# First attention of a two-layer kernel: the value product moved behind the sum over keys, ScalarE's work reordered, the search's sums moved to another bank

## Chip, cores and metric

The kernel runs on one core of one Trainium2 chip, as one program. The metric is the device time of one execution in microseconds (us), as the median of several executions.

## The reference, cut to what matters

Two transformer-like layers run over `x` of 2 batches x 2048 tokens x 256 channels. The change lies in the first layer's attention, a linear attention with 16 heads of 16 channels:

```python
h = _layernorm(x, axis=-1) * (1 + ca) + sa            # ca, sa: one row of 256 for each batch
q, k, v = h @ Wqkv                                    # split in three, by heads
gates = sigmoid(h @ Wg + bg)
q = elu(q * gates) + 1.0
k = elu(k * gates) + 1.0
kv = einsum('bhnd,bhne->bhde', k, v)                  # sum over all tokens of the batch
out = einsum('bhnd,bhde->bhne', q, kv)
out = out / (einsum('bhnd,bhd->bhn', q, k.sum(axis=2)) + 1e-08)
x = x + ga * (out @ Wp + bp)
```

Behind it come a mixture of eight experts (each expert takes the top 513 tokens of a batch by router probability), a second, causal attention, and a second set of experts with one expert for each token. All arithmetic of the first attention is float32.

## The kernel before

Tokens lie in tiles of 128. Four tiles form a group of 512 tokens; there are 4 groups (`GB`) in each of the two batches (`B`). The 256 channels are two halves of 128 (`K`), called half 0 and half 1 below. Every engine has its own hand-written instruction list, in which order is fixed; semaphores join the lists.

The first attention runs for each batch in two stages. The **key pass** loops over the 4 groups `i` and, within each, over the halves `c` (this is where the change is). The **output pass** (`for s in range(SLOTS)`, 24 slots) then multiplies the queries by the summed `kv_ext` (L1810), divides, projects, and normalises again for the experts.

In one step (group, half) of the key pass the engines do this:

- TensorE: the gate product (two matmuls of 512 columns, L1766, bank 4), the query and key products (L1766, banks 2 and 3); four transposes of the previous step's keys (`turn_k`, L1741, bank 6); the values of two of the group's four tiles (four matmuls of 256 columns, L1781, bank 5); in half 1 the eight transposes of the next group's normalised rows (`turn`, L1681, banks 0 and 1); and the previous step's sum of keys times values (`add_kv`, four matmuls of 130 columns, L1748, bank 7, where two columns of ones give the sum of keys).
- ScalarE: tanh for the gate (L769), the copy of the turned keys to `k_tok` (L761), the copy of the values to `v_tok` (L773), the exponential (L775), and in half 1, last, `modulate` (L739), which makes the next group's `hT` from banks 0 and 1.
- VectorE: two gated products `uqk` (L1177), `min(u, 0)` into `mqk` (L1179), then in half 0 the next group's statistics (`ln_stats`) and in half 1 its normalised rows `xn` (`ln_apply`, L1026), then `kT` and `qT` (L1195, L1196).
- GpSimd: one small power for each group gives `rstd` (L592).

A float32 matmul of the program appears in the trace as two records. `add_kv` of a step needs `v_tok` and `k_tok`; TensorE's next gate product needs `hT`. At the end of a key pass the last keys are turned, copied and summed, VectorE masks the sum into `kv_ext` (L1213, L1214), and the output pass starts.

In the second batch, VectorE and TensorE also run, between these, a search for the 513th largest probability of each expert in the first batch: 15 rounds, two in each step. A round is a sum over partitions on TensorE (`sum_counts`, L1690, a bfloat16 matmul into the first columns of bank 0), a test of the sum (`take_digit`, L1050), and a new comparison (`next_round`, L1056 to L1062 and three counts at L1034). `sum_counts` stands behind the gate product and behind the key product in TensorE's list, so these wait for VectorE's counts. Because the search uses bank 0, `turn` in the second batch waits for `took_made`.

```python
act.wait_ge(v_ready, K * g + c + 1)
nc.scalar.activation(v_tok[...], bank[5][...], ACT.Copy).then_inc(v_made, 1)
act.wait_ge(min_made, K * g + c + 1)
nc.scalar.activation(mqk[:], mqk[:], ACT.Exp).then_inc(exp_made, 1)
```

## Time and profile before

| | |
|---|---|
| median of 3 runs | 1394.26 us (1393.94 to 1397.81) |
| the profiled execution | 1395.16 us, its span 1393.4 us |
| TensorE matmuls busy | 1280.0 us (92% of the span) |
| VectorE, ScalarE, GpSimd busy | 840.6, 597.0, 401.5 us |
| mean granted TensorE clock | 0.954 |
| key pass of the first batch | 12.50 to 102.19 us |
| key pass of the second batch | 163.02 to 255.42 us |

A row of the timeline has a start in us, a length in us, the engine, the line and operation, what is written from what, the shapes and a count; in brackets stands the idle time of the engine before it and what ended it. `PE` is TensorE's matmul stream and `PEld` its weight loads, `DVE` is VectorE, `ACT` ScalarE, `POOL` GpSimd. The length of a row of several matmuls reaches to the modelled end of the last one, so the pace is better read from the start of one row to the start of the next.

### The profile page before, as it was taken

Reading aid. Unit: us, or ns where it says so; the run is one execution under the profiler, and the core shown is the slowest. Engines: PE = TensorE matmul, PEld = TensorE weight load, DVE = VectorE, ACT = ScalarE, POOL = GpSimd, SP = SyncE. Lnnn points to the kernel's source line nnn. Section 1 sums busy time; section 2 is a strip of 40 time slices with the busy share of each in tenths; the row PEclk is TensorE's granted clock in tenths of the full one; section 3 lists DMA queues with packets and bytes.
Section 4 is the critical chain, followed back from the end, with each engine's and each line's share of the span. In section 5 each row is a group of like instructions: output and inputs, shape, how many; then the busy total and the mean of one; then the engine's idle time right before and its main releaser. Section 6 shows DMA issues by size and latency. Waiting matters only on the chain.

```text
span 1393.4 us, 23976 instructions
## 1 busy us (share of the span) xinstructions
PE 1280.0 (92%) x7884; PEld 1064.6 (76%) x7885; DVE 840.6 (60%) x2524; ACT 597.0 (43%) x1366; POOL 401.5 (29%) x322
## 2 busy tenths in 40 slices
PE   7989889878999999999998999999973599999996
PEld 4557545668999999999995566666662599999995
DVE  5467387876787767666654277777668433333332
ACT  3332223236777977877862333222210323322231
POOL 1000000012665655655543011111001133333332
PEclk9999799988999999999999999999986799999998
DMA  7001300024544544543644100000005666555650
GB/s 253 0 0 61 124 1 1 31 88 129 134 119 115 134 118 117 137 130 99 178 106 145 53 16 31 31 31 30 31 16 179 233 186 186 172 172 180 186 156 7
DMA packets 84211, 143.42 MB, mean 103 GB/s; under 512 B 13648, under 2 KB 69568, under 8 KB 77984
## 3 DMA queue, kind: packets, MB, share of 16 engines
q1 hardware_dynamic: 63328, 115.95, 23.9%
q0 software_dynamic: 20800, 26.44, 10.7%
q8 instruction: 43, 0.70, 0.2%
q14 instruction: 40, 0.33, 0.1%
HBM read 112.79 MB, written 30.49 MB: 103 GB/s over the span
## 4 chain that ended last, share of the span: by engine, by line
PE 70%; issue 23%; DVE 3%; ACT 2%; POOL 1%; DMA 1%; POOLq 0%; DVEq 0%; SPq 0%; ACTq 0%
PE bank L1938 13%; PE bank L1885 13%; PE bank L2133 10%; PE bank L2156 10%; PE bank L1994 6%; PE bank L2088 2%; PE bank L2003 2%; PE bank L2010 2%; PE bank L2092 2%; PE bank L1998 2%; PE bank L1868 1%; PE bank L1876 1%; PE bank L2054 1%; PE bank L2094 1%; PE bank L2064 1%
## 5 line engine op out<-in xcount | busy, mean ns | idle before, releaser
L592 POOL TENSOR_TENSOR rstd<-var_eps,half 128x4 f32<-128x4 f32 x48 | 57.2, 1191 | 564.1 <-DVE var_eps L1017 564.1
L655 POOL DMA_INDIRECT acc_dram<-y_out,put_tok x80 | 141.0, 1762 | 165.4 <-DVE y_out L1321 153.5
L1364 DVE TENSOR_TENSOR hid_lo<-hid,hid_hi 128x258 fp32r<-128x258 f32 (+1 forms) x256 | 109.3, 427 | 129.2 <-ACT hid L843 127.2
L925 ACT ACTIVATE o_midT<-bank,o_b 128x128 f32<-128x128 f32 x312 | 85.2, 382 | 203.0 <-DVE o_b L1616 189.4
L839 ACT ACTIVATE hid_hi<-bank,b_now 128x258 fp32r<-128x258 f32 (+1 forms) x256 | 123.5, 482 | 90.2 <-PE bank L1938 87.0
L1938 PE MATMUL bank<-pT_hi,w_hi 128*128 128x256 f32 (+1 forms) x512 | 150.7, 294 | 4.0 <-DVE pT_lo L1293 2.4
L1885 PE MATMUL bank<-hid_hi,w_hi 128*128 128x256 f32 (+1 forms) x512 | 147.3, 288 | 0.0
L2133 PE MATMUL bank<-oT,w_now 128*128 128x128 f32 x1248 | 147.0, 277 | 0.0
L1938 PE MATMUL bank<-pT_hi,w_lo 128*128 128x256 f32 (+1 forms) x512 | 146.0, 285 | 0.0
L1938 PE MATMUL bank<-pT_lo,w_hi 128*128 128x256 f32 (+1 forms) x512 | 145.6, 284 | 0.0
L1885 PE MATMUL bank<-hid_lo,w_hi 128*128 128x256 f32 (+1 forms) x512 | 144.7, 283 | 0.0
L1885 PE MATMUL bank<-hid_hi,w_lo 128*128 128x256 f32 (+1 forms) x512 | 144.5, 282 | 0.0
L2133 PEld LDWEIGHTS bank<-oT,w_now 128*128 128x128 f32 x1248 | 143.9, 194 | 0.1
L2156 PE MATMUL bank<-e_w,o_midT 128*128 x624 | 141.0, 379 | 0.0
L2156 PEld LDWEIGHTS bank<-e_w,o_midT 128*128 128x128 f32 x624 | 115.8, 191 | 14.0
L843 ACT ACTIVATE hid<-bank,b_now 128x258 f32<-128x258 f32 (+1 forms) x256 | 122.7, 479 | 0.0
L713 POOL DMA_INDIRECT y_dram<-o_out,slot_to x39 | 61.9, 1587 | 182.2 <-DVE o_out L1647 176.8
L645 POOL DMA_INDIRECT picked<-norm_dram,pick_tok x80 | 97.3, 1217 | 37.6 <-issue 23.5
L1938 PEld LDWEIGHTS bank<-pT_hi,w_hi 128*128 128x128 f32 x512 | 98.2, 192 | 5.0 <-DVE pT_lo L1293 2.5
L1938 PEld LDWEIGHTS bank<-pT_lo,w_hi 128*128 128x128 f32 x512 | 98.3, 192 | 0.0
L1938 PEld LDWEIGHTS bank<-pT_hi,w_lo 128*128 128x128 f32 x512 | 97.7, 191 | 0.0
L1885 PEld LDWEIGHTS bank<-hid_hi,w_hi 128*128 128x128 f32 x512 | 96.7, 189 | 0.2
(288 smaller groups left out, 2529.1 us busy)
## 6 DMA issues: line engine op xcount, KB each, us to landing
w_now<-ew_in SPq DMA_DIRECT2D x39, 1024.0 KB, 6.4
w_raw<-L_ffn_w_in SPq DMA_DIRECT2D x32, 1024.0 KB, 5.1
e_w<-ew_in SPq DMA_DIRECT2D x8, 1024.0 KB, 10.3
feat_dram<-feat_n SPq DMA_DIRECT2D x8, 514.0 KB, 3.3
norm_dram<-xn SPq DMA_DIRECT2D x8, 512.0 KB, 3.0
acc_dram<-X SPq DMA_DIRECT2D x8, 512.0 KB, 4.1
y_dram<-X SPq DMA_DIRECT2D x8, 512.0 KB, 3.0
X<-L_attn_x_in SPq DMA_DIRECT2D x1, 2048.0 KB, 17.6
```

The costliest lines, as they stand in the source:

```text
L645: nc.gpsimd.indirect_dma_start(out=picked[0:n, q % 2, j], out_offset=None, in_=norm_dram[q // (RUNS // B)], in_offset=rows_at(pick_tok, q, ...
L655: nc.gpsimd.indirect_dma_start(out=acc_dram, out_offset=rows_at(put_tok, q, j), in_=y_out[0:n, q % 2, j], in_offset=None, bounds_check=B * ...
L713: nc.gpsimd.indirect_dma_start(out=out, out_offset=bass.IndirectOffsetOnAxis(ap=slot_to[:, n:n + 1], axis=0), in_=o_out[:, n % 2], in_offs ...
L839: nc.scalar.activation(hid_hi[:, m, 0:n], bank[2 + m % 3][:, 0:n], ACT.Gelu, bias=b_now[:, v, m:m + 1]).then_inc(hid_hi_made, 1)
L843: nc.scalar.activation(hid[:, m % 4, 0:n], bank[2 + m % 3][:, 0:n], ACT.Gelu, bias=b_now[:, v, m:m + 1]).then_inc(hid_made, 1)
L925: nc.scalar.activation(o_midT[:, u, m], bank[1 + m // 2][:, (m % 2) * P:(m % 2 + 1) * P], ACT.Relu, bias=o_b1[:, u, m:m + 1]).then_inc(o_m ...
L1364: nc.vector.tensor_tensor(hid_lo[:, m, 0:n], hid[:, m % 4, 0:n], hid_hi[:, m, 0:n].bitcast(f32), ALU.subtract).then_inc(hid_lo_made, 1)
L1885: last = nc.tensor.matmul(bank[6 + c][:, 0:n], w[:, v, 1, at_c], h[:, m, 0:n], start=m == 0 and a == 0, stop=m == M - 1 and a == 2)
L1938: here = nc.tensor.matmul(bank[2 + m % 3][:, 0:n], w[:, v, 0, k * F + m * P:k * F + (m + 1) * P], p[:, r, k, 0:n], start=k == 0 and a == 0 ...
L1994: last = nc.tensor.matmul(bank[2 + i % 2][:], a_w1[:, a, k, m * P:(m + 1) * P], aT[:, k], start=k == 0, stop=k == K - 1)
L2133: last = nc.tensor.matmul(bank[1 + m // 2][:, (m % 2) * P:(m % 2 + 1) * P], w1_now[:, a, k, m * P:(m + 1) * P], oT1[:, u, k], start=k == 0 ...
L2156: last = nc.tensor.matmul(bank[5 + u][:, 0:C], o_midT[:, u, m], e_w2[:, bass.ds(e, 1), m].rearrange("p e c -> p (e c)"), start=m == 0, sto ...
```

## The change

**The value product.** The sum over tokens of key times value is linear in the value, and the value is a linear map of the normalised row: with `xn` the normalised row, `v = (xn * (1 + ca) + sa) @ Wv`. The kernel after sums `xn` times key over the batch (`add_kx`, eight matmuls of 128 columns for each step, where `add_kv` had four of 130), and applies `(1 + ca)` and `Wv` once at the end of the batch. The part with `sa` is a constant row of values (`shift_kv`), worked out from `shift_wide` at the start of the batch and multiplied by the sum of keys. That sum comes from an accumulating output of VectorE's `kT` instruction (`k_parts`). The value matmuls of each step, `v_tok` and its copy are gone. The zeroing matmul of bank 7 covers 512 columns in place of 260.

**ScalarE's list.** `min(u, 0)` on VectorE becomes `Relu(-u)` on ScalarE, with `scale=-1.0` in the exponential. The next group's `xn` is written by ScalarE (four instructions, `scale=rstd`, `bias=less_mean`) where VectorE wrote it; VectorE makes `less_mean` at the start of half 1. In half 1 ScalarE's order is now tanh, `xn`, the copy of the turned keys, `modulate`, `Relu`, `Exp`.

**TensorE's list and the search.** `turn_k` stands behind the query product in half 0 and behind the key product in half 1, ahead of the search's sum. The search's sums and transpose go to bank 5, columns 256 and up, and `turn` no longer waits for `took_made`. Two semaphores of constants are merged into one; the waits on it stay where they were.

```diff
@@ -119,7 +120,10 @@
         kT = sb("kT", [P, 2, GN], on=l0)
         qT = sb("qT", [P, K, N], on=l0)
         k_tok = sb("k_tok", [P, 2, GT, P], on=l0)
-        v_tok = sb("v_tok", [P, 2, GT, K, P + 2], on=l0)
+        kxT = sb("kxT", [P, K, C], on=l0)
+        shift_wide = sb("shift_wide", [P, K, P], on=l0)
+        shift_kv = sb("shift_kv", [P, K, P], on=l0)
+        k_parts, k_sum = sb("k_parts", [P, K, GB], on=l0), sb("k_sum", [P, K], on=l0)
...
-                        if c or i:
-                            turned_k(g - 1 + c, 1 - c)
-                        act.wait_ge(v_ready, K * g + c + 1)
-                        nc.scalar.activation(v_tok[:, u, 2 * c:2 * c + 2, :, 0:P], bank[5][:].rearrange("p (a k c) -> p a k c", a=2, k=K), ACT.Copy).then_inc(v_made, 1)
+                        if not c and i:
+                            turned_k(g - 1, 1)
+                        if c and i < GB - 1:
+                            act.wait_ge(shift_made, (GB - 1) * b + i + 1)
+                            for j in range(GT):
+                                nc.scalar.activation(xn[:, 1 - u, j], X[:, (g + 1) * GT + j], ACT.Identity, scale=rstd[:, j:j + 1],
+                                                     bias=less_mean[:, j:j + 1]).then_inc(xn_made, 1)
+                        if c:
+                            turned_k(g, 0)
+                        if c and i < GB - 1:
+                            modulate(b, 0, 0, 2 * GB * b + i + 1, 1 - u)
+                        act.wait_ge(u_made, 2 * (K * g + c + 1))
+                        nc.scalar.activation(mqk[:], uqk[:], ACT.Relu, scale=-1.0).then_inc(min_made, 1)
                         act.wait_ge(min_made, K * g + c + 1)
-                        nc.scalar.activation(mqk[:], mqk[:], ACT.Exp).then_inc(exp_made, 1)
+                        nc.scalar.activation(mqk[:], mqk[:], ACT.Exp, scale=-1.0).then_inc(exp_made, 1)
                         if b == 0 and c == 0 and i in ROWS_AT:
                             copy_rows(0, i - ROWS_AT[0])
-                    if i < GB - 1:
-                        modulate(b, 0, 0, 2 * GB * b + i + 1, 1 - u)
                 turned_k(GB * (b + 1) - 1, 1)
+                act.wait_ge(kv_added, b + 1)
+                for k in range(K):
+                    nc.scalar.activation(kxT[:, k], bank[7][:, k * C:(k + 1) * C], ACT.Copy, scale=mod_col[:, 0, 1, k, b:b + 1]).then_inc(kx_made, 1)
                 if b == 0:
                     act.wait_ge(mod_step, 4)
                 for s in range(SLOTS):
...
                     nc.vector.tensor_scalar(gate_bias[:], gate_bias[:], 0.5, None, ALU.mult).then_inc(w_scaled, 1)
                     nc.vector.tensor_scalar(wqkv[:, :, 0:2 * C], wqkv[:, :, 0:2 * C], 0.5, None, ALU.mult).then_inc(w_scaled, 1)
+                nc.vector.tensor_copy(shift_wide[:], mod_col[:, 0, 0, :, b:b + 1].to_broadcast([P, K, P])).then_inc(kvx_made, 1)
+                mask = head_mask[:].rearrange("p (o c) -> p o c", o=1).to_broadcast([P, K, P])
+                from_bank = bank[5][:, 0:K * P].rearrange("p (k c) -> p k c", k=K)
+                dve.wait_ge(kx_ready, 2 * b + 1)
+                nc.vector.tensor_tensor(shift_kv[:], from_bank, mask, ALU.mult).then_inc(kvx_made, 1)
                 for i in range(GB):
                     g, u = GB * b + i, i % 2
                     for c in range(K):
                         h = 2 * (K * i + c)
+                        if c and i < GB - 1:
+                            dve.wait_ge(rstd_made, n + i + 2)
+                            nc.vector.scalar_tensor_tensor(less_mean[:], mean[:], -1.0, rstd[:], ALU.mult, ALU.mult).then_inc(shift_made, 1)
+                            dve.wait_ge(shift_made, (GB - 1) * b + i + 1)
                         if b and h == 0:
-                            open_search(0, bank[0][:, 0:P])
+                            open_search(0, bank[5][:, C:C + P])
                         elif b:
-                            take_digit(0, h - 1, bank[0][:, 0:3])
+                            take_digit(0, h - 1, bank[5][:, C + P:C + P + 3])
                             next_round(0, h - 1)
                         dve.wait_ge(th_made, K * g + c + 1)
                         dve.wait_ge(qk_ready, K * g + c + 1)
                         for a in range(2):
                             nc.vector.scalar_tensor_tensor(uqk[:, a], th[:], 1.0, bank[2 + a][:], ALU.add, ALU.mult).then_inc(u_made, 1)
                         dve.wait_ge(u_made, 2 * (K * g + c + 1))
-                        nc.vector.tensor_scalar(mqk[:], uqk[:], 0.0, None, ALU.min).then_inc(min_made, 1)
                         if b:
-                            take_digit(0, h, bank[0][:, 0:3])
+                            take_digit(0, h, bank[5][:, C + P:C + P + 3])
 
                         if i < GB - 1 and c == 0:
                             if b == 0 and i < 2:
                                 dve.wait_ge(x_loaded[i + 1], 16)
                             ln_stats(tiles_of(g + 1), n + i + 1)
-                        elif i < GB - 1:
-                            ln_apply(tiles_of(g + 1), [xn[:, 1 - u, j] for j in range(GT)], n + i + 1)
                         if b == 0 and i == GB - 1 and c == 1:
                             copy_columns(0, 2, 4, 1, bank[0])
                         if b:
                             next_round(0, h)
                         dve.wait_ge(exp_made, K * g + c + 1)
 
-                        nc.vector.scalar_tensor_tensor(kT[:, c], uqk[:, 1], 0.0, mqk[:, 1], ALU.max, ALU.add).then_inc(qkp_made, 1)
...
                         if b and c == 0:
                             add_output_bias(g)
                 n += GB
-                dve.wait_ge(kv_added, b + 1)
+                nc.vector.tensor_reduce(k_sum[:], k_parts[:], AX.X, ALU.add).then_inc(kvx_made, 1)
+                dve.wait_ge(kvx_made, KV_STEPS * b + 3)
                 for c in range(K):
-                    kv = bank[7][:, c * (P + 2):(c + 1) * (P + 2)]
-                    nc.vector.tensor_tensor(kv_ext[:, c, 0:P], kv[:, 0:P], head_mask[:], ALU.mult).then_inc(kvx_made, 1)
-                    nc.vector.tensor_scalar(kv_ext[:, c, P:P + HC], head_of[:], kv[:, P:P + 1], None, ALU.mult).then_inc(kvx_made, 1)
+                    nc.vector.tensor_scalar(kv_ext[:, c, P:P + HC], head_of[:], k_sum[:, c:c + 1], None, ALU.mult).then_inc(kvx_made, 1)
+                    nc.vector.tensor_scalar(shift_kv[:, c], shift_kv[:, c], k_sum[:, c:c + 1], None, ALU.mult).then_inc(kvx_made, 1)
+                dve.wait_ge(kx_ready, 2 * (b + 1))
+                nc.vector.tensor_tensor(kv_ext[:, :, 0:P], from_bank, mask, ALU.mult).then_inc(kvx_made, 1)
+                dve.wait_ge(kvx_made, KV_STEPS * b + 8)
+                nc.vector.tensor_tensor(kv_ext[:, :, 0:P], kv_ext[:, :, 0:P], shift_kv[:], ALU.add).then_inc(kvx_made, 1)
                 dve.wait_ge(bias_added, GB * (b + 1))
                 for s in range(SLOTS):
                     if s < TB:
@@ -1730,7 +1755,7 @@
                     turn(n, 0)
                     pe.wait_ge(mod_step, 2)
                     pe.wait_ge(w_loaded, 48)
-                nc.tensor.matmul(bank[7][:, 0:K * (P + 2)], zeros[0:1, :], wg[0:1].rearrange("p k c -> p (k c)")[:, 0:K * (P + 2)], start=True, stop=True, skip_group_check=True)
...
 
-                def add_kv(g, c, u, end):
+                def add_kx(g, c, u, end):
                     pe.wait_ge(kt_made, K * g + c + 1)
-                    pe.wait_ge(v_made, K * (g + 1))
-                    for j in range(GT):
-                        last = nc.tensor.matmul(bank[7][:, c * (P + 2):(c + 1) * (P + 2)], k_tok[:, c, j], v_tok[:, u, j, c],
-                                                start=False, stop=j == GT - 1, skip_group_check=True)
+                    for k in range(K):
+                        for j in range(GT):
+                            last = nc.tensor.matmul(bank[7][:, k * C + c * P:k * C + (c + 1) * P], xn[:, u, j, k * P:(k + 1) * P], k_tok[:, c, j],
+                                                    start=False, stop=j == GT - 1, skip_group_check=True)
                     if end:
                         last.then_inc(kv_added, 1)
 
+                pe.wait_ge(kvx_made, KV_STEPS * b + 1)
+                for c in range(K):
+                    for k in range(K):
+                        last = nc.tensor.matmul(bank[5][:, c * P:(c + 1) * P], shift_wide[:, k], wqkv[:, k, 2 * C + c * P:2 * C + (c + 1) * P],
+                                                start=k == 0, stop=k == K - 1)
+                last.then_inc(kx_ready, 1)
                 for i in range(GB):
                     g, u = GB * b + i, i % 2
                     pe.wait_ge(hT_made, K * (n + i + 1))
...
+                                    turn_prob(0, bank[5][:, C:C + P])
                                 else:
-                                    sum_counts(0, p - 1, bank[0][:, 0:3])
-
-                        if c or i:
-                            turn_k(g - 1 + c, 1 - c)
-                        wait(pe, v_made, K * g + c)
-                        for j in (2 * c, 2 * c + 1):
-                            for k in range(K):
-                                last = nc.tensor.matmul(bank[5][:, (j % 2) * C:(j % 2 + 1) * C], hT[:, u, k, j * P:(j + 1) * P],
-                                                        wqkv[:, k, 2 * C:3 * C], start=k == 0, stop=k == K - 1)
-                        last.then_inc(v_ready, 1)
+                                    sum_counts(0, p - 1, bank[5][:, C + P:C + P + 3])
+
                         if b == 0 and c == 0 and i in ROWS_AT:
                             if i == ROWS_AT[0]:
                                 pe.wait_ge(mod_loaded[1], 16)
...
                             pe.wait_ge(row_copied, 2 * (i - ROWS_AT[0]) + 2)
                         if c and i < GB - 1:
-                            if b:
-                                pe.wait_ge(took_made, 2 * (K * i + c) + 1)
                             turn(n + i + 1, 1 - u)
                         if c or i:
-                            add_kv(g - 1 + c, 1 - c, u if c else 1 - u, False)
+                            add_kx(g - 1 + c, 1 - c, u if c else 1 - u, False)
                 turn_k(g, 1)
-                add_kv(g, 1, u, True)
+                add_kx(g, 1, u, True)
                 n += GB
-                pe.wait_ge(kvx_made, 2 * K * (b + 1))
+                pe.wait_ge(kvx_made, KV_STEPS * b + 3)
+                for c in range(K):
+                    for k in range(K):
+                        pe.wait_ge(kx_made, K * b + k + 1)
+                        last = nc.tensor.matmul(bank[5][:, c * P:(c + 1) * P], kxT[:, k, c * P:(c + 1) * P], wqkv[:, k, 2 * C + c * P:2 * C + (c + 1) * P],
+                                                start=k == 0, stop=k == K - 1)
+                last.then_inc(kx_ready, 1)
+                pe.wait_ge(kvx_made, KV_STEPS * (b + 1))
                 pe.wait_ge(row_step, 6 + 2 * B)
                 for s in range(SLOTS):
```

## Rows read from the trace of the kernel before

**Rows 1.** Windows: both key passes; busy us of engines, granted clock, DMA share, GB/s

```profile
12.50:102.19 89.69, 84.64 (x316) 49.79 (x315) 47.52 (x105) 31.50 (x45) 3.79 (x3) 1.00 0.18 61
163.02:255.42 92.40, 81.97 (x306) 47.19 (x307) 64.99 (x264) 28.28 (x40) 3.02 (x3) 0.93 0.06 21
```

**Rows 2.** Groups of the first key pass; busy us, mean ns, idle before

```profile
L1781 PE MATMUL bank<-wqkv,hT 128*128 128x256 f32 x64 | 15.1, 380 | 0.0
...
L1748 PE MATMUL bank<-v_tok,k_tok 128*128 128x130 f32 x64 | 8.7, 279 | 1.5 <-ACT v_tok L773 0.8 <-ACT k_tok L761 0.7
L775 ACT ACTIVATE mqk<-mqk 128x1024 f32<-128x1024 f32 x8 | 8.4, 1050 | 0.0
...
L1179 DVE TENSOR_SCALAR mqk<-uqk 128x1024 f32<-128x1024 f32 x8 | 5.6, 694 | 0.3
...
L1026 DVE TENSOR_SCALAR xn<-X,mean,rstd 128x256 f32<-128x256 f32 x12 | 4.1, 407 | 0.0
```

**Rows 3.** Timeline, TensorE, first key pass, group 1

```profile
44.50 1.06 PE L1748 MATMUL bank<-v_tok,k_tok 128*128 128x130 f32 x8
45.39 1.88 PE L1766 MATMUL bank<-hT,wg 128*128 128x512 f32 x4
47.11 3.60 PE L1766 MATMUL bank<-hT,wqkv 128*128 128x512 f32 x8
50.55 0.60 PE L1741 MATMUL bank<-ident,kT 128*128 128x128 f32 x4
50.98 1.89 PE L1781 MATMUL bank<-wqkv,hT 128*128 128x256 f32 x8
53.33 1.65 PE L1681 MATMUL bank<-ident,xn 128*128 128x128 f32 x8 [0.46 <-DVE xn L1026]
54.81 1.06 PE L1748 MATMUL bank<-v_tok,k_tok 128*128 128x130 f32 x8
56.07 1.98 PE L1766 MATMUL bank<-hT,wg 128*128 128x512 f32 x4 [0.20 <-ACT hT L739]
```

**Rows 4.** Timeline, TensorE, second key pass, around the search's sums

```profile
174.81 0.17 PE L1690 MATMUL bank<-count,same_e 128*128 128x3 bf16 x1
...
180.83 0.18 PE L1690 MATMUL bank<-count,same_e 128*128 128x3 bf16 x1 [2.30 <-DVE count_out L1034]
180.87 5.38 PE L1766 MATMUL bank<-hT,wqkv 128*128 128x512 f32 x8
...
203.03 0.18 PE L1690 MATMUL bank<-count,same_e 128*128 128x3 bf16 x1 [1.02 <-DVE count_out L1034]
...
223.95 0.18 PE L1690 MATMUL bank<-count,same_e 128*128 128x3 bf16 x1 [1.01 <-DVE count_out L1034]
```

**Rows 5.** Timeline, VectorE, second key pass, group 1

```profile
197.29 1.28 DVE L1177 SCALAR_TENSOR_TENSOR uqk<-th,bank 128x512 f32<-128x512 f32 x2 [1.77 <-PE bank L1766]
...
204.22 1.23 DVE L989 TENSOR_TENSOR X<-X,bp_ga 128x1024 f32<-128x1024 f32 x1
```

**Rows 6.** Timeline, all engines, end of the second key pass

```profile
251.24 0.69 DVE L1195 SCALAR_TENSOR_TENSOR kT<-uqk,mqk 128x512 f32<-128x512 f32 x1
...
251.99 0.66 PE L1741 MATMUL bank<-ident,kT 128*128 128x128 f32 x4 [0.45 <-DVE kT L1195]
...
253.33 1.16 PE L1748 MATMUL bank<-v_tok,k_tok 128*128 128x130 f32 x8 [0.69 <-ACT k_tok L761]
254.60 0.29 DVE L1213 TENSOR_TENSOR kv_ext<-bank,head_mask 128x128 f32<-128x128 f32 x1 [2.07 <-PE bank L1748]
...
255.42 0.73 PE L1810 MATMUL bank<-kv_ext,qT 128*128 128x136 f32 x4 [0.93 <-DVE kv_ext L1214]
...
257.71 0.38 ACT L787 ACTIVATE oT<-bank 128x256 f32<-128x256 f32 x1 [4.44 <-PE bank L1825]
```

**Rows 7.** Windows: two stretches with short work of TensorE

```profile
182.00:184.00 2.00, 2.00 (x4) 0.72 (x3) 1.85 (x7) 0.00 (x0) 0.00 (x0) 0.55 0.00 0
272.00:274.00 2.00, 0.80 (x3) 0.41 (x3) 2.00 (x6) 0.97 (x3) 0.00 (x0) 1.00 0.00 0
```

More of the change, by code:

```diff
@@ L86, in program @@
         rstd = sb("rstd", [P, GT])
+        less_mean = sb("less_mean", [P, GT])
         logit = sb("logit", [P, T, E])
@@ L374, in program @@
         HOTS = 5 * G
+        KV_STEPS = 9
         SLOTS1 = HOTS + 19
@@ L1732, in _ @@
                     pe.wait_ge(w_loaded, 48)
[L1733 removed]
+                nc.tensor.matmul(bank[7][:], zeros[0:1, :], wg[0:1].rearrange("p k c -> p (k c)"), start=True, stop=True, skip_group_check=True)
                 if b:
@@ L1768, in _ @@
                                 last.then_inc(gate_ready if what == 0 else qk_ready, 1)
+                            if what == 1 + c and (c or i):
+                                turn_k(g - 1 + c, 1 - c)
                             if b and what != 1:
```

55 lines of the change are left out of this document (28 added, 27 removed).

## Prediction

> **What bounds the kernel now.** I read the page first: TensorE is busy for 92% of the span, VectorE for 60%, ScalarE for 43%. That is a mean over stages, so I asked for the windows of the two key passes, which hold nearly all of the change [rows 1]. In the first, TensorE is busy 84.6 of 89.7 us and VectorE 47.5: the stage is as long as TensorE's list. In the second, VectorE is busy 65.0 of 92.4 us, TensorE 82.0 at a granted clock of 0.93: there the two hand over to each other. Then I read the timelines of one group in each pass, for the pace of each kind of matmul and for what ends each idle time [rows 3 to 5], and the end of a pass, where every engine waits in turn [rows 6].
>
> **Paces.** From start to start, a 512-column record takes 0.43 us (1.72 us for four), so one of 256 columns 0.215; a transpose of keys 0.108 (0.43 for four); a record of `add_kv` 0.111 (0.89 for eight) [rows 3]. The length of a row overstates these.
>
> **First key pass, step by step.** Each step loses the value product, 8 records or 1.72 us. It gains 16 records in `add_kx` for the 8 of `add_kv`: 1.78 for 0.89 us. In half 0 the net is 1.72 - 0.89 = 0.83 us saved. Half 1 takes 10.68 us before (45.39 to 56.07) [rows 3]. Its products, 5.16, transposes of keys, 0.43, eight transposes of rows at the free pace, 0.87, and `add_kx`, 1.78, make 8.24, if TensorE never waits: 2.44 saved. Of these, 0.83 is the net of the products, 0.61 is that today each transpose of `turn` waits for one of VectorE's rows (1.48 us in place of 0.87), and the rest is the waits for `xn` and `hT`.
>
> Does it never wait? I count from the end of the key product of half 0. VectorE needs 1.5 us for `uqk` and 2.2 for the statistics; ScalarE runs `Relu` and `Exp` meanwhile, so `kT` and `qT` end at 5.1; `rstd` is there at 5.3, so `less_mean` ends at 5.5, and ScalarE's four `xn` at 7.1 to 7.6. TensorE passes `add_kx`, 1.78, and the three products, 5.16, and the transposes of keys at 7.4. So `turn` waits at most 0.2 us. Four `xn` on ScalarE are not in the trace: 0.38 us each by the nearest row of that size, 0.53 by half of the exponential's 1.05 for 1024 columns, as bounds [rows 2, 6]; I take 0.38. `hT` is ready 1.4 us behind `turn`, and `add_kx` covers 1.78. In half 1 the exponential now stands behind `modulate` and `Relu`: it ends 4.8 us after the key product, `kT` at 5.6, and TensorE asks for it at 6.5, behind the next gate and query products. That is 0.9 us of cover; a slower `Relu` eats it.
>
> The sum of this pass: start, +1.0 (the zeroing over 512 columns and 8 records of `shift_kv`; 1.1 us at the fast pace, twice that while the clock is slow, and 0.3 of it stands in an idle gap); group 0, -1.5 (half 0 loses 1.72, but its first exponential still waits for the table of the function, and half 1 then waits for it); groups 1 and 2, -3.3 each; group 3, half 0, -0.8; the end, +2.7. Together -5.2 us.
>
> **The end of a pass.** Before, 4.18 us lie between the start of the last `kT` and the first product of the output pass: 0.75 to the transposes, 1.34 to `add_kv`, 1.27 to VectorE's mask, 0.82 for the mask [rows 6]. After: 0.75 and 1.34; `add_kx` with its latency 1.78 + 0.38; two scaled copies `kxT`, 0.38 each, overlapping, 0.7 with the hand-over; 8 records and latency, 1.3; mask and add over 256 columns, 0.41 each by the nearest row of that size, 0.9 with their waits [rows 2, 6]. That is 7.2, so +3.0. `Relu` in place of `min` adds up to 0.36 to the last exponential (1.05 against 0.69) [rows 2], but the copy of the values no longer stands ahead of it. I take +2.7 in the first batch, where VectorE's bias additions stand in the old path, and +3.1 in the second. Bounds: +2 if the copies and the last two operations overlap, +4.5 if each hand-over costs another 0.3.
>
> **Second key pass.** The loop is: counts of the search, `sum_counts`, query and key product, `uqk`, statistics, next counts. Between the key product of half 0 and the next sum VectorE has `uqk`, `min`, the test, statistics and a round: 203.03 against 197.29 for the start of `uqk` is 5.7 us [rows 4, 5]. Without `min` (0.61 in the queue) it is 5.4 counted from the product. Then 3.44 of products, 0.43 of turned keys, 0.6 of waiting for the next counts (today the bias addition starts 6.9 us behind `uqk` and takes 1.2 [rows 5]; less `min`, with `less_mean`, a test and a round behind it, that makes 9.9 from the product), 0.87 `turn`, 1.78 `add_kx`, 1.72 gate, 3.44, 0.43 and 0.1 of sums: 18.2 us for a group, against 223.95 - 203.03 = 20.9 [rows 4]. So -2.7 for each of groups 1 and 2. VectorE's own work falls by `min` and `xn` (5.6 + 4.1 us over the pass [rows 2]); `xn` no longer stands between its counts. Group 0 keeps a slow-clock stretch and goes from 22.2 (174.81 to the key product's end at 197.0 [rows 4, 5]) to 19.3, -2.9; group 3 saves 0.9; the start costs 0.6 (`shift_kv` lies behind `modulate`, the clock rises at about the same moment); the end +3.1. That is -5.5.
>
> **The clock.** TensorE idles 2.30 us ahead of the sum at 180.83, and the eight products behind it take 5.38 us in place of 3.60, at a granted clock of 0.55, that is mostly at 1.2 and not 2.4 GHz: +1.8 us [rows 3, 4, 7]. At 272 to 274, with 0.80 busy of 2 us at granted 1.00, the stretch behind it is slower too; gaps of 1.0 us at 203.03 cost nothing [rows 4, 7]. The change widens that gap to about 1.9 us in groups 1 and 2, as TensorE reaches it sooner. That lies between a gap that did nothing and one that cost 1.8. I take 1.4 for the two together, bounds 0 and 3.6. In group 0 the gap grows from 2.3 to 3.7, with the same fall as before, I take it. The pass: -4.1 us.
>
> What stands outside costs nothing: the merged semaphore of constants has the same waits, no DMA is added or moved, and the experts' weights wait for nothing that changes. What the two passes gain moves everything behind them, as they are in series with it.
>
> **Weighed against the notes.** The `Relu` is the place where a rule speaks against the change: VectorE does 1024 columns of `min` in 0.69 us, ScalarE an exponential of the same shape in 1.05 [rows 2]. The Trainium skill, "ScalarE: Activation LUTs", section "Rules for kernel authors", says to put relu, max and min on VectorE and not on ScalarE. By that, with the exponential on the path of all 16 steps, the sum would be 16 x 0.36 = 5.8 us worse; by the rows it is on the path in three or four of them. The trace agrees with the direction.
>
> **Sum.** -5.2 - 4.1 = -9.3 against the profiled execution's 1395.2: 1385.9. It lies 0.9 above the median of the runs shown, so on the median's scale about 1385.
>
> **Rivals.** *Part of it, chance 0.17.* The clock falls in the widened gaps of every group, and at the ends of passes, where TensorE's pieces are now further apart: three to four more falls than I took, at 1.8 each, 1388 to 1392. For it: 180.83. Against it: the end of the first pass has TensorE busy little and keeps 1.00 [rows 1]. The Trainium skill, "TensorE: Matmul & The Clock Gate", Part 1, has the gate fall to 1.2 GHz after idleness; this trace shows that at 182 us. *No change, 0.07.* In the second pass the search's chain bounds all, and the time that TensorE frees turns into waiting: then its gain is only the end's loss, +3, and with -5.2 the time is 1392. Against it: `xn` (1.4 us) and `min` leave just that chain. *The exponential is late, slower than before, 0.04.* ScalarE is in order, so in half 1 `Exp` waits for `xn`, `modulate` and `Relu`. Its price is the excess over the 0.9 us of cover, in 14 steps. To reach 1398.5, 13 us must be lost against my sum, 0.9 a step, so the exponential has to end 1.8 us later than I have it. ScalarE's work of a group is then some 10 us of 16, which speaks against it. *More, 0.1.* No fall of the clock and group 0 losing its own: 1378 to 1381. *The forecast, 0.62,* 1381 to 1389.
>
> Range: 1380 to 1391. About 0.3%, 4.2 us, is what a measurement here can tell from no change, so faster means under 1390.1: the forecast, more, and most of the partial case, 0.84; within, 0.12; slower, 0.04.
>
> **What will show it.** The first pass is 84 to 85 us, no row of 256-column value products, `turn` in about 0.9 us with no wait for `xn` of over 0.3. A group of the second pass is about 18 us from sum to sum. The end is 7 us from `kT` to the output pass. The gap ahead of the second sum is about 2 us; granted clock in the second pass stays near 0.93. Wrong would be: `turn` waiting for ScalarE, the keys' transposes waiting for `kT` in half 0, or a granted clock under 0.9.

## The result, and the profile after

The changed kernel takes 1388.6 us in the median of seven runs (1386.17 to 1392.13), the kernel before, run beside it, 1396.34: ratio 0.9949, interval 0.9932 to 0.9966. That is 7.7 us less, where 9.3 were forecast. The profiled execution is the slowest of the seven: 1392.13 us, span 1390.4 (before 1393.4). So the change was run again unaltered: 1387.78 us, ratio 0.9942 [0.9926, 0.9958], profiled span 1387.6. Where a term differs between these two profiles, both numbers stand below. A profile shows one execution, and the medians are over several: no profile of the change shows the whole 7.7 us.

The windows of both key passes of the changed kernel, and of four stretches in them (columns as in [rows 1]):

```profile
12.95:103.75 90.80, 83.35 (x332) 51.13 (x331) 40.34 (x100) 41.62 (x59) 3.85 (x3) 0.93 0.18 60
164.35:250.13 85.78, 74.28 (x322) 45.27 (x323) 58.44 (x259) 39.27 (x54) 3.02 (x3) 0.93 0.06 21
96.00:98.00 2.00, 1.71 (x8) 1.71 (x9) 1.96 (x6) 0.24 (x1) 0.00 (x0) 0.50 0.03 8
...
98.00:100.00 2.00, 2.00 (x10) 1.78 (x9) 0.29 (x2) 0.00 (x0) 0.00 (x0) 0.50 0.00 0
...
181.00:183.00 2.00, 2.00 (x3) 0.67 (x2) 1.83 (x8) 0.95 (x2) 0.00 (x0) 0.50 0.00 0
...
246.00:248.00 2.00, 1.34 (x7) 1.08 (x6) 0.00 (x0) 0.84 (x2) 0.00 (x0) 0.50 0.00 0
```

The first pass is not shorter but 1.1 us longer than in [rows 1], with its clock down from 1.00 to 0.93; the second is 6.6 us shorter. Both ends (96 to 100, 246 to 248) run at granted 0.50, which is 1.2 GHz. The groups of the first pass that answer to [rows 2]:

```profile
L1773 PE MATMUL bank<-k_tok,xn 128*128 128x128 f32 x128 | 19.1, 312 | 1.4 <-ACT k_tok L766 1.4
...
L787 ACT ACTIVATE mqk<-uqk 128x1024 f32<-128x1024 f32 x8 | 8.5, 1058 | 14.5 <-DVE uqk L1201 14.5
L789 ACT ACTIVATE mqk<-mqk 128x1024 f32<-128x1024 f32 x8 | 8.5, 1057 | 0.2
...
L780 ACT ACTIVATE xn<-X,less_mean,rstd 128x256 f32<-128x256 f32 x12 | 6.2, 589 | 1.0 <-DVE less_mean L1191 1.0
```

`Relu` costs ScalarE just what `Exp` does, and `xn` 589 ns a row where VectorE took 407 [rows 2]. The timeline of TensorE: group 0 and group 1 of the first pass, its end, and the second pass at the search's sums and at its end. It answers to [rows 3, 4, 6].

```profile
28.93 0.66 PE L1766 MATMUL bank<-ident,kT 128*128 128x128 f32 x4 [0.49 <-DVE kT L1216]
30.36 0.33 PE L1706 MATMUL bank<-ident,xn 128*128 128x128 f32 x1 [0.78 <-ACT xn L780]
...
32.44 3.29 PE L1773 MATMUL bank<-k_tok,xn 128*128 128x128 f32 x16
...
46.68 1.88 PE L1797 MATMUL bank<-hT,wg 128*128 128x512 f32 x4
48.40 3.60 PE L1797 MATMUL bank<-hT,wqkv 128*128 128x512 f32 x8
51.83 0.60 PE L1766 MATMUL bank<-ident,kT 128*128 128x128 f32 x4
52.27 1.04 PE L1706 MATMUL bank<-ident,xn 128*128 128x128 f32 x8
53.14 2.03 PE L1773 MATMUL bank<-k_tok,xn 128*128 128x128 f32 x16
55.01 1.45 PE L1797 MATMUL bank<-hT,wg 128*128 128x512 f32 x3
...
88.46 0.60 PE L1766 MATMUL bank<-ident,kT 128*128 128x128 f32 x4
...
94.49 1.12 PE L1766 MATMUL bank<-ident,kT 128*128 128x128 f32 x4 [2.69 <-DVE kT L1216]
96.29 3.78 PE L1773 MATMUL bank<-k_tok,xn 128*128 128x128 f32 x16 [0.69 <-ACT k_tok L766]
100.73 2.04 PE L1831 MATMUL bank<-wqkv,kxT 128*128 128x128 f32 x8 [0.66 <-ACT kxT L795]
103.75 1.50 PE L1841 MATMUL bank<-kv_ext,qT 128*128 128x136 f32 x5 [0.97 <-DVE kv_ext L1239]
...
179.53 0.18 PE L1715 MATMUL bank<-count,same_e 128*128 128x3 bf16 x1 [3.42 <-DVE count_out L1049]
179.57 5.37 PE L1797 MATMUL bank<-hT,wqkv 128*128 128x512 f32 x8
...
199.07 0.18 PE L1715 MATMUL bank<-count,same_e 128*128 128x3 bf16 x1 [1.63 <-DVE count_out L1049]
...
217.24 0.18 PE L1715 MATMUL bank<-count,same_e 128*128 128x3 bf16 x1 [1.64 <-DVE count_out L1049]
...
243.49 2.96 PE L1773 MATMUL bank<-k_tok,xn 128*128 128x128 f32 x16 [0.69 <-ACT k_tok L766]
247.11 2.04 PE L1831 MATMUL bank<-wqkv,kxT 128*128 128x128 f32 x8 [0.66 <-ACT kxT L795]
```

See four things. In group 1, `turn` runs in 0.87 us (52.27 to 53.14) with no wait, and half 1 takes 8.33 us (46.68 to 55.01). At the end of the first pass TensorE idles 2.69 us for `kT`, and the 16 records of `add_kx` behind it, a row of 2.03 us in group 1, are a row of 3.78. In the second pass no fall of the clock follows the waits of 1.63 and 1.64 us for the counts, while 3.42 us at 179.53 are followed by eight products in 5.37 us, as in [rows 4]. And its end is slow as well. What delayed `kT` in the first pass is read from VectorE's timeline:

```profile
87.90 2.36 DVE L1004 TENSOR_TENSOR X<-X,bp_ga 128x1024 f32<-128x1024 f32 x2
90.18 1.27 DVE L1201 SCALAR_TENSOR_TENSOR uqk<-th,bank 128x512 f32<-128x512 f32 x2
...
93.73 0.69 DVE L1216 SCALAR_TENSOR_TENSOR kT<-uqk,mqk 128x512 f32<-128x512 f32 x1 [1.88 <-ACT mqk L789]
```

TensorE's key product was done at 88.46, but VectorE was busy until 90.18 with work that it does once in the batch, the bias additions last: `uqk` starts 1.7 us late. (The run with the minimum in the first pass alone, below, shows that `Relu` has a part in this.) The same stretch of the kernel before, TensorE's timeline:

```profile
94.19 1.89 PE L1781 MATMUL bank<-wqkv,hT 128*128 128x256 f32 x8
...
98.51 0.66 PE L1741 MATMUL bank<-ident,kT 128*128 128x128 f32 x4 [0.52 <-DVE kT L1195]
99.85 1.16 PE L1748 MATMUL bank<-v_tok,k_tok 128*128 128x130 f32 x8 [0.69 <-ACT k_tok L761]
102.19 1.08 PE L1810 MATMUL bank<-kv_ext,qT 128*128 128x136 f32 x7 [1.18 <-DVE kv_ext L1214]
```

There the value product (94.19) stands in the wait, of which 0.52 us is left, and the clock stayed up.

### The profile page after: what moved, and what is told of

Its sections match the earlier page's. It is cut to its first block, busy times and chain, and to the rows that moved or that the text cites. A ratio compares the mean times of both kernels' runs of the same rounds, so it can differ in the third digit from the quotient of the medians.

```text
span 1390.4 us, 24056 instructions
## 1 busy us (share of the span) xinstructions
PE 1274.8 (92%) x7916; PEld 1070.2 (77%) x7917; DVE 827.1 (59%) x2516; ACT 618.1 (44%) x1394; POOL 401.1 (29%) x321
## 4 chain that ended last, share of the span: by engine, by line
PE 70%; issue 23%; DVE 3%; ACT 2%; POOL 1%; DMA 1%; POOLq 0%; DVEq 0%; SPq 0%; ACTq 0%
PE bank L1969 13%; PE bank L1916 13%; PE bank L2164 10%; PE bank L2187 10%; PE bank L2025 6%; PE bank L2119 2%; PE bank L2034 2%; PE bank L2041 2%; PE bank L2029 2%; PE bank L2123 2%; PE bank L1899 1%; PE bank L1907 1%; PE bank L2085 1%; PE bank L2125 1%; PE bank L2095 1%
## 5 line engine op out<-in xcount | busy, mean ns | idle before, releaser
L1916 PEld LDWEIGHTS bank<-hid_lo,w_hi 128*128 128x128 f32 x512 | 97.1, 190 | 0.0
```

Source lines behind the costliest of these rows:

```text
L1916: last = nc.tensor.matmul(bank[6 + c][:, 0:n], w[:, v, 1, at_c], h[:, m, 0:n], start=m == 0 and a == 0, stop=m == M - 1 and a == 2)
```

## The experiments

All ratios are to the kernel before, run on the same chip beside them. Pass lengths are from one profile each (before 89.7 and 92.4 us; the change 90.8 and 85.8; its repeat 87.9 and 86.6). The kernel before was not equally fast beside all of them: its median was 1396.1 to 1396.3 us beside the change, the repeat, the value product's move alone, the bias additions later and the filled ends, and 1394.5 beside the others. Between the two groups, compare ratios and not times.

**The change again, unaltered.**

> The changed kernel once more, unaltered, for a second profile beside the three below. In the first profile the end of the first key pass, from the end of the last key product to the output pass, took 15.3 us, where before it took 8.4. If that is a matter of the order of VectorE's work, it is 14 to 16 us here too; if it was chance of the clock alone, it is 9 to 12. The time: 0.993 to 0.997 of the kernel before.

0.9942 [0.9926, 0.9958]. The second profile has the same wait of 2.69 us at the end of the first pass, but its clock falls a piece later and rises a piece sooner: 13.5 us from the last key product's end to the output pass, against 15.3 (88.46 to 103.75), and 8.4 before.

**The value product's move alone**, with the places of `turn_k` and of the search's sums that belong to the change: minimum and rows back on VectorE, the modulation behind the exponential.

```diff
-                        nc.scalar.activation(mqk[:], uqk[:], ACT.Relu, scale=-1.0).then_inc(min_made, 1)
+                        nc.vector.tensor_scalar(mqk[:], uqk[:], 0.0, None, ALU.min).then_inc(min_made, 1)
...
-                                nc.scalar.activation(xn[:, 1 - u, j], X[:, (g + 1) * GT + j], ACT.Identity, scale=rstd[:, j:j + 1],
+                            ln_apply(tiles_of(g + 1), [xn[:, 1 - u, j] for j in range(GT)], n + i + 1)
```

> Only the value product's move (and the search's sums in bank 5 and the keys' transposes further ahead): min is back on VectorE, the normalised rows are back on VectorE, and ScalarE's modulation is behind the exponential again. By the prediction's terms the first key pass keeps most of its gain, as it is as long as TensorE's list (a half 1 of 8.8 to 9.5 us), and the second pass has VectorE's longer chain between the search's counts: a group of 19.5 to 20.5 us in place of 18.2. Time 1390 to 1394. Rival: the rearrangement is worth nothing, and the time is that of the changed kernel, 1386 to 1390. Second rival: the value product is worth nothing by itself and the time is that of the kernel before.

1408.22 us, 1.0094 [1.0079, 1.0110]: 12 us slower than before, outside the expectation and both of its rivals. Passes 94.3 and 101.3 us. TensorE in group 1 of its first pass:

```profile
51.20 0.60 PE L1758 MATMUL bank<-ident,kT 128*128 128x128 f32 x4
53.98 2.21 PE L1698 MATMUL bank<-ident,xn 128*128 128x128 f32 x8 [2.18 <-DVE xn L1034]
55.98 2.93 PE L1765 MATMUL bank<-k_tok,xn 128*128 128x128 f32 x16
58.75 1.88 PE L1789 MATMUL bank<-hT,wg 128*128 128x512 f32 x4
```

TensorE waits 2.18 us for VectorE's rows, which stand behind `uqk` and `min`. The value product's 1.72 us used to lie just there; 2.18 less 1.72 is the 0.46 of [rows 3]. Behind it the clock falls, in groups 1 and 2: the transposes and `add_kx` take 4.77 us (53.98 to 58.75). In group 0, behind an even longer wait of 2.31 us, the clock held and they took 3.36. Half 1 of group 1 is 12.7 us, against 10.68 before. The shorter list of products buys nothing until its cover is replaced.

**The order alone**: the kernel before, with its value product, but with `Relu` and the rows on ScalarE and the modulation ahead.

> The kernel before with ScalarE's part of the change alone: Relu and the next group's rows on ScalarE, modulation ahead of Relu and exponential; the value product, its copy and its sum stay in every step, and the search stays in bank 0. Theory: TensorE's list is as long as before in the first pass, so only the waits for rows and hT go (about 1.5 us in each of three halves), and VectorE's chain shortens in the second: 1388 to 1394. If the two parts were independent, this kernel would gain about 20 us (the change gains 8, the value product alone loses 12), which is more than all waits of TensorE in both passes; I expect them not to be. Rival: ScalarE's list, now with rows, Relu and the values' copy, becomes late, and the time is 1396 to 1402.

1394.54 us, 1.0002 [0.9993, 1.0012], just outside the expected 1388 to 1394. Passes 89.9 and 91.0. So one part alone costs 12 us, the other alone gives nothing, and together they give 8: TensorE's list is shorter only where `xn` doesn't wait for VectorE.

**The rows back on VectorE**, all else as changed.

> The changed kernel with one part undone: the next group's normalised rows are written by VectorE again, behind the gated products; min stays a Relu on ScalarE and the modulation stays ahead of it. Theory from the run with the value product alone (there the transposes of rows wait 2.2 us for VectorE's rows, in each half 1): here too TensorE waits, some 1.5 us in half 1 as no min stands ahead of the rows, and the exponential ends later still, so keys' transposes wait as well. Time 1395 to 1403, most of what the value product alone lost. Rival: the loss there came from min and from the order of the exponential, and this kernel is within 2 us of the changed one.

1397.79 us, 1.0035 [1.0021, 1.0050]: the gain is gone, and 3 us more. Its ten runs lie between 1393.84 and 1403.47 us, and the profile is of the fastest. Passes 93.6 and 90.6. Same place, TensorE, then the end of this first pass:

```profile
53.33 1.84 PE L1699 MATMUL bank<-ident,xn 128*128 128x128 f32 x8 [1.58 <-DVE xn L1036]
54.97 3.43 PE L1766 MATMUL bank<-k_tok,xn 128*128 128x128 f32 x16
58.23 1.88 PE L1790 MATMUL bank<-hT,wg 128*128 128x512 f32 x4
...
100.02 0.66 PE L1759 MATMUL bank<-ident,kT 128*128 128x128 f32 x4 [2.72 <-DVE kT L1209]
101.36 2.05 PE L1766 MATMUL bank<-k_tok,xn 128*128 128x128 f32 x16 [0.69 <-ACT k_tok L766]
```

Without `min` ahead of it the wait is 1.58 us, 0.60 less than with the value product's move alone. Behind it the clock falls in group 1, and in group 2, behind the same 1.58 us, it does not. At the end of the pass TensorE waits 2.72 us for `kT`, as long as in the changed kernel, and here the clock holds: 6.2 us from the transposes to the output pass (100.02 to 106.25), where the change took 9.3 and its repeat 7.5. So the length of a wait alone doesn't decide whether the clock falls behind it.

**The minimum back on VectorE**, all else as changed.

```diff
-                        nc.scalar.activation(mqk[:], uqk[:], ACT.Relu, scale=-1.0).then_inc(min_made, 1)
+                        nc.vector.tensor_scalar(mqk[:], uqk[:], 0.0, None, ALU.min).then_inc(min_made, 1)
```

> The changed kernel with one part undone: min is back on VectorE, the rows and the modulation stay where the change put them. Theory: with the rows on ScalarE the exponential's chain has about 0.9 us of cover in the first pass, so min against Relu is worth nothing there and 0.3 us at each end; in the second pass VectorE's 0.6 us more a step are on the search's chain, up to 2 us. Time within 3 us of the changed kernel, 1387 to 1391. Rival, the rule that relu and min belong on VectorE: then this kernel is faster than the changed one, 1383 to 1386.

1388.09 us, 0.9956 [0.9944, 0.9969]: no clear difference to the change in the median, as expected. But the profile has two differences that cancel, which were not expected: the first pass is 83.9 us (4 to 7 less), the second 92.1 (5 to 6 more). In the second, TensorE at the sum in group 2:

```profile
216.20 0.18 PE L1714 MATMUL bank<-count,same_e 128*128 128x3 bf16 x1 [2.23 <-DVE count_out L1047]
216.24 5.38 PE L1796 MATMUL bank<-hT,wqkv 128*128 128x512 f32 x8
```

`min` stands between `uqk` and the counts: the wait is 2.23 us and not 1.64, and the clock falls behind it: the row of eight products is 5.38 us and not 3.68, and the group 20.1 (204.49 to 224.63) in place of 18.2. Group 1 shows the same. With the value product's move alone the same wait of 2.23 us stands in groups 1 and 2, and only the first is followed by a fall. In the first pass there are no counts, and `min` is only the quicker of the two.

**The minimum on VectorE in the first pass alone.**

```diff
+                        if b:
+                            act.wait_ge(u_made, 2 * (K * g + c + 1))
+                            nc.scalar.activation(mqk[:], uqk[:], ACT.Relu, scale=-1.0).then_inc(min_made, 1)
...
+                        nc.scalar.activation(mqk[:], mqk[:], ACT.Exp, scale=1.0 - 2.0 * b).then_inc(exp_made, 1)
...
+                        if b == 0:
+                            nc.vector.tensor_scalar(mqk[:], uqk[:], 0.0, None, ALU.min).then_inc(min_made, 1)
```

> The changed kernel with the minimum put back on VectorE in the first key pass alone; the second keeps Relu on ScalarE. Nothing is left out. Theory: each place is the right one for its pass. With the minimum on VectorE in both passes the first pass took 83.9 us in its profile and the second 92.1; with Relu in both 87.9 to 90.8 and 85.8 to 86.6. So the two good halves add up: first pass 84 to 85, second 86, and 4 us less than the change, ratio 0.991 to 0.992 of the kernel before. Rival: the 84 us were one execution in which the clock happened not to fall, and the place of the minimum is worth nothing in either pass, as the medians say: first pass 87 to 90, ratio 0.994 to 0.995.

1383.87 us (1382.58 to 1384.83), 0.9923 [0.9909, 0.9937]. Against the run with the minimum on VectorE in both passes, beside which the kernel before was as fast, only the second pass differs, and no run of the one reaches the other (there 1386.66 to 1389.73): `Relu` on ScalarE is worth 4.2 us there. Against the change only the first pass differs: 10.6 us under the kernel before, where the change and its repeat are 7.7 and 8.3 under it, and the intervals overlap. Passes 84.7 and 86.7, the two good halves. The end of its first pass:

```profile
91.21 0.66 PE L1769 MATMUL bank<-ident,kT 128*128 128x128 f32 x4 [0.94 <-DVE kT L1219]
92.56 2.05 PE L1776 MATMUL bank<-k_tok,xn 128*128 128x128 f32 x16 [0.69 <-ACT k_tok L766]
95.27 1.21 PE L1834 MATMUL bank<-wqkv,kxT 128*128 128x128 f32 x8 [0.66 <-ACT kxT L796]
97.45 1.19 PE L1844 MATMUL bank<-kv_ext,qT 128*128 128x136 f32 x8 [0.97 <-DVE kv_ext L1242]
```

The bias additions stand where they stood, but with the minimum on VectorE `kT` of half 0 starts 0.1 us ahead of the next gate product (81.65 against 81.78) and not 1.3 behind it (84.57 against 83.31), so they are done sooner: `uqk` starts at 87.26, 0.3 us behind the key product and not 1.7. The wait is 0.94 us, the clock holds, and from `kT` (90.46 in VectorE's timeline) to the output pass it is 7.0 us, 7.2 in the prediction; in the changed kernel 10.0 (93.73 to 103.75).

**The bias additions later**: those of tile group 0 behind the last `uqk`, the rest behind the sum of the keys.

```diff
+                            add_output_bias(0)
...
-                            add_output_bias(2)
-                            add_output_bias(3)
...
+                    for early in range(1, GB):
+                        add_output_bias(early)
```

> In the first batch the four bias additions are moved on VectorE: one behind the last gated products, three behind the sum of keys. Theory: in the changed kernel they hold up the last gated products (these start 1.7 us behind the key product), TensorE then idles 2.7 us and its clock falls to 1.2 GHz for the whole end of the pass; moved, the end of the first pass takes 11 to 12 us in place of 15.3, and the time falls by 2 to 4 us against the changed kernel. Rival: the clock falls anyway, as the exponential's chain leaves TensorE idle over 1 us; then only the 1.5 us of the late start are gained.

1387.85 us, 0.9933 [0.9918, 0.9948], no different from the change, where 2 to 4 us less were expected. In the profile, of the slowest of its six runs, `uqk` is on time and the wait is down to 1.22 us, but TensorE's next records are slow all the same:

```profile
92.80 0.66 PE L1765 MATMUL bank<-ident,kT 128*128 128x128 f32 x4 [1.22 <-DVE kT L1217]
94.14 3.64 PE L1772 MATMUL bank<-k_tok,xn 128*128 128x128 f32 x16 [0.69 <-ACT k_tok L766]
```

From the last key product's end to the output pass it is 12.4 us (88.25 to 100.62), against 15.3 and 13.5: the start on time shows, and the clock still costs (7.8 us from the transposes on, where it is 6.2 with the clock at 1.00).

**Filling the ends**: six matmuls at the end of both passes (two of 512 columns, four of 256), into a bank that holds nothing then. Nobody reads what they make; they add work and take none away.

```diff
+                for fill in range(2):
+                    nc.tensor.matmul(bank[4][:], ident[:], wg[:].rearrange("p k c -> p (k c)"), start=True, stop=True)
                 turn_k(g, 1)
+                nc.tensor.matmul(bank[4][:, 0:C], ident[:], wg[:, 0], start=True, stop=True)
                 add_kx(g, 1, u, True)
...
```

> Six float32 matmuls whose results nobody reads are put into TensorE's waits at the end of each key pass (two of 512 columns ahead of the last transposes of keys, four of 256 behind them). Theory of the clock: the end of a pass at 2.4 GHz in place of 1.2 saves 2 to 3 us a pass, so the time falls by 3 to 5 us against the changed kernel, and the granted clock of both ends is 1.00. Rival: the clock stays down or is not what makes the ends long; then the fillers cost up to 1 us a pass or nothing.

1383.65 us, 0.9907 [0.9893, 0.9922]: 4.1 us less than the repeat beside it, as expected. The same stretch, now at the full clock:

```profile
94.37 0.66 PE L1766 MATMUL bank<-ident,kT 128*128 128x128 f32 x4 [0.98 <-DVE kT L1216]
...
95.71 2.05 PE L1773 MATMUL bank<-k_tok,xn 128*128 128x128 f32 x16 [0.25 <-ACT k_tok L766]
...
98.42 1.21 PE L1836 MATMUL bank<-wqkv,kxT 128*128 128x128 f32 x8 [0.22 <-ACT kxT L795]
```

`kT` comes as late as in the changed kernel (94.37 against 94.49 for its transposes); the waits are filled and the clock differs, and the output pass starts at 100.60 and not 103.75. At the end of the second pass it is 16.5 us from the last gate to the output pass, against 18.2. (Two profiles can't show that the fills did this: without them the run with the rows back has the same 16.5 us, 239.85 to 256.33. The medians do.)

**Bias later, smaller fills, and a fill in group 0 of the second pass** (three of 512 columns in its wait of 3.42 us).

> The bias additions moved as in the run for them, fillers at the ends cut to what the shorter waits hold (one of 512 and five of 256 columns), and three fillers of 512 columns in the 3.4 us wait in group 0 of the second pass. Theory of the clock: the ends at 2.4 GHz and the later start gone, 11 us for the first end, and the eight products behind that wait take 3.6 us in place of 5.4; time 1380 to 1383. Rival: with the fillers the granted clock rises only where it had fallen, but the fillers delay the sum: no gain over the run with fillers at the ends, 1383.7.

1383.87 us, 0.9920 [0.9908, 0.9933], no better than the fills alone, where 1380 to 1383 were expected. TensorE at the filled wait:

```profile
175.87 0.18 PE L1714 MATMUL bank<-count,same_e 128*128 128x3 bf16 x1 [0.85 <-DVE count_out L1049]
175.91 3.68 PE L1796 MATMUL bank<-hT,wqkv 128*128 128x512 f32 x8
```

The sum comes no later than without the fill, and the clock holds: the products are a row of 3.68 us, where the other profiles with this wait of 3.42 us have 5.1 to 6.7. From the gate product of half 1 to that of group 1 it is 12.4 us (170.49 to 182.92), against 13.8 and 13.5 in the two profiles of the change. So the fill bought some 1.2 us of this stretch. The whole of group 0, 18.9 us against 19.6 and 18.8, hides it, as this profile started the group at the slow clock and the repeat did not. The medians show no gain from it.

**The minimum in the first pass, bias later and fills at the ends.**

> The same, with the bias additions of the first pass moved behind the last columns and the unread matmuls at the ends of both passes (one of 512 and five of 256 columns in each; they write to a bank that nobody reads at that time, and add nothing to the result). Theory: the fills keep the clock at 1.00 over the ends, worth 4 us in the median, and the minimum's place another 3 to 4 that do not overlap with it beyond the end of the first pass, where both shorten the same waits: ratio 0.989 to 0.991. Rival: both buy the same thing, TensorE's clock at the end of the first pass, so together they give what the fills alone gave, 0.991 to 0.992.

1381.62 us (1379.99 to 1383.02), 0.9904 [0.9885, 0.9922]: the lowest median of all, but its interval overlaps that of the minimum's place alone. Its first pass is that of the run without fills, 84.7 us, so there the rival is right: both buy the same clock. Its second end is 16.5 us in place of 18.4, which is what the fills add between these two profiles.

## Why the prediction was right, and where it was not

The time was inside the range, the sign right, and of the 9.3 us forecast 7.7 came. How near it came is in part luck: terms missed both ways, and they cancel. Terms measured between the same marks, against the kernel before (us):

| stretch | forecast | changed kernel | repeat | minimum on VectorE in pass 1 |
|---|---|---|---|---|
| pass 1: start, to the key product of half 0 | +1.0 | +1.4 | +2.0 | +2.1 |
| rest of group 0 | -1.5 | 0.0 | -1.3 | -1.7 |
| groups 1 and 2 | -6.6 | -6.2 | -6.6 | -6.6 |
| group 3, half 0 | -0.8 | -0.9 | -0.9 | -0.9 |
| end (last gate to output pass) | +2.7 | +6.9 | +5.1 | +2.1 |
| pass 1 | -5.2 | +1.1 | -1.8 | -5.0 |
| pass 2: start, to the first sum | +0.6 | -2.0 | -1.1 | -1.1 |
| group 0 | -2.9 | -2.7 | -2.9 | -2.9 |
| groups 1 and 2 | -5.4 | -5.5 | -5.5 | -5.5 |
| clock in the widened gaps | +1.4 | 0 | 0 | 0 |
| group 3 and end | +2.2 | +3.6 | +3.8 | +3.8 |
| pass 2 | -4.1 | -6.6 | -5.8 | -5.8 |

The two passes of the changed kernel gain 5.5 us in its profile, and its span 3.0; in the repeat they gain 7.6, and the span 5.8. The prediction put everything outside the passes at nothing; there 2.5 and 1.8 us were lost.

*Right: the body of both passes.* Half 1 of a group takes 8.33 us, forecast 8.24; sum to sum in the second pass is 18.17 us (199.07 to 217.24), forecast 18.2. The argument that `turn` would find its rows ready holds although one was mis-sized: four `xn` on ScalarE take 2.06 us, 0.49 apart and not 0.38; in group 1 they start at 49.18, early enough to hide it. The runs with the rows back (its median is 3.3 us over the kernel before, the change's 7.7 under it) and the value move alone show that this step carries the whole gain, which the prediction named but didn't price.

*The term that was mis-sized: the end of the first pass, +2.7 forecast, +6.9 measured (+5.1 in the repeat).* The chain from `kT` was right at the full clock: 7.2 forecast, 7.0 measured where the clock held. Two things were missed. The prediction listed VectorE's bias additions as part of the old path, but not that TensorE, now 5 us ahead, would ask for `uqk` while they still run: 1.7 us. `Relu`, for which it took up to 0.36 us, is what makes them late: with the minimum on VectorE the wait for `kT` is 0.94 us and not 2.69, the bias additions unmoved. And it gave the clock's fall there to a rival, with the argument that the old end kept 1.00 [rows 1]; but the old end had the value product in it. The fall's price is the difference to the fill run, with `kT` as late: from the transposes to the output pass 6.2 us there, 9.3 in the profile of the change and 7.5 in its repeat, so 3.0 and 1.2 us. The Trainium skill, "TensorE: Matmul & The Clock Gate", section "Loop structure matters more than you think", holds that a copy by VectorE between groups of matmuls doesn't make TensorE go cold. Here VectorE's work is the search's counts and the keys, not such a copy. The waits of 1.63 and 1.64 us on it agree, with the clock unmoved behind all 16 of them in eight profiles; a fall stands behind the waits of 3.42 us, behind three of the four of 2.23, and behind both of 2.69, but not behind the one of 2.72.

*The clock's term in the second pass, +1.4, was none*, its lower bound: the gap was 1.64 us where 1.9 was forecast. The run with `min` back shows how near it was: behind 2.23 us there the clock fell in groups 1 and 2, for 1.7 us each. So most of the 2 us a group that `Relu` gives comes not from its own time but from the clock, which held behind the shorter gap. The start of the second pass was better than forecast, -2.0 for +0.6: the added records fill the wait for `hT`, and the gate product behind them takes 2.2 us (168.38 to 170.57) where it took 3.6. At its end the clock falls in both profiles of the change.

*The rule weighed.* The Trainium skill, "ScalarE: Activation LUTs", section "Rules for kernel authors", puts relu, max and min on VectorE. The prediction expected that going against this costs nothing in most steps. In the medians the two places are a tie (0.9956 against 0.9949 and 0.9942). But it is a tie of two effects, by the passes of the profiles 4 to 7 us and 5 to 6 us: in the first pass VectorE is the better place, in the second ScalarE, and following each pass's own answer gives 0.9923.

*The rivals.* "Part of it" happened in half of its mechanism: the clock fell at the ends of passes, not in the gaps of every group. The time, 1388.6, lies in its 1388 to 1392 and in the forecast's 1381 to 1389, so it doesn't tell them apart. (Three to four falls at 1.8 us on 1385 make 1390.4 to 1392.2; the rival's 1388 doesn't come out of its own sum.) "No change" and "the exponential late" did not: with TensorE freed, the second pass shortened by 6.6 us, and no row of group 1 waits for `kT`.

*Open.* From the end of the second pass to the experts' first transposes the change took 64.4 us and its repeat 59.6 (before 60.8), and the profiled executions of the first two fill runs lose some 4 us among the experts' first visits and lie 5 to 8 us over their medians. What decides this from one execution to the next was not tried, nor what decides whether the clock falls behind a wait; a cause by the wait's length alone is ruled out by the pairs above. The new places of `turn_k` and of the search's sums were in every run but the one of the order alone, and were not tried by themselves. In group 0 of the first pass TensorE waits 0.49 us for the first exponential, behind ScalarE's table load of 1.28 us, and 0.78 for `xn`; whether the clock falls behind it (at 32.44 a row of 3.29 us, in the repeat 1.95) differs between executions too.

## What to carry to other kernels

A product that looks like waste can be the cover of a chain on another engine: before taking it out, find what ended just behind it, and move that chain's last link first. Count the wait that remains, and count it at the ends of a loop as well as in its body: here the end was where the forecast was furthest off, and where TensorE's clock fell in both profiles. And an operation's better engine is a matter of the place: ask in each pass which engine's queue has the next late thing behind it.

## What was not expected of the hardware

- A little more of a wait could be worth far more than itself: 1.63 us ahead of the sums of groups 1 and 2 was followed by no fall of the clock in eight profiles, 2.23 us in the same place by one in three cases of four, at 1.7 us each.
- But a wait of the same length and place went either way: 2.23 us with and without a fall, 1.58 us too, and at the end of the first pass 2.69 us with one and 2.72 us without. Behind 0.94 us there the clock held in one profile up into the output pass, and in the run with the minimum back it fell at that pass's start.
- Six unread matmuls in each pass's end made the kernel 4 us faster (0.9907 against 0.9942), though they add work.
- ScalarE's row operation with scale and bias from pointers, 128x256 f32, comes every 0.49 us (2.06 for four), where its copy of that size had 0.38 [rows 6]; `Relu` over 1024 columns takes 1.06 us, as long as `Exp`.
